# The last tiles of layer 1's chunks fetched row by row, with row numbers from registers

**Profiler page.** How to read it: one execution, slowest core, us unless ns; L and a number is a source line. 1 busy time by engine, 2 the same in 40 slices (tenths; PEclk the granted TensorE clock), 3 DMA queues, 4 the chain that set the end, 5 groups by cost and what they waited for, 6 DMA issues and landing times.

```text
span 1230.8 us, 22570 instructions
## 1 busy us (share of the span) xinstructions
PE 1002.4 (81%) x5501; PEld 745.6 (61%) x5501; DVE 1009.4 (82%) x3611; ACT 742.8 (60%) x1932; POOL 855.8 (70%) x868
## 2 busy tenths in 40 slices
PE   4689968988998779999999967777777677786776
PEld 3577947776777557777788745555455453343433
DVE  7999979999999997779777649899888776555554
ACT  6897739998899496555554369775788860000000
POOL 1687757777777677777777037777777777777774
PEclk7799969999899899999999979989999998868786
DMA  4411123333333436666666333333333333444443
GB/s 151 106 32 37 39 83 103 102 101 104 101 102 104 151 95 185 205 203 195 196 209 202 107 125 107 105 105 105 105 105 104 105 104 109 121 119 119 123 123 93
DMA packets 84148, 147.38 MB, mean 120 GB/s; under 512 B 17399, under 2 KB 58890, under 8 KB 84026
## 3 DMA queue, kind: packets, MB, share of 16 engines
q0 software_dynamic: 39936, 103.19, 30.5%
q1 hardware_dynamic: 44090, 42.75, 10.4%
HBM read 112.81 MB, written 32.99 MB: 118 GB/s over the span
## 4 chain that ended last, share of the span: by engine, by line
DVE 34%; PE 29%; POOL 11%; issue 10%; DMA 8%; ACT 5%; DVEq 1%; POOLq 0%; SPq 0%; ACTq 0%
PE bank L1283 14%; POOL rows L487 11%; PE bank L1398 11%; DVE x_sb L956 9%; DMA rows<-table,idx 7%; DVE oh_m L941 5%; DVE oh_t L889 5%; PE bank L1264 3%; DVE oh_p L877 3%; ACT oh_f L540 3%; DVE oh_f L882 2%; DVE oh_m L944 2%; DVEq L948 1%; DMA x_sb<-in_x_dram 1%; ACT x_sb L510 1%
## 5 line engine op out<-in xcount | busy, mean ns | idle before, releaser
L487 POOL DMA_INDIRECT rows<-table,idx x784 | 761.5, 971 | 305.9 <-issue 262.2
L1283 PE MATMUL bank<-rows,oh_m 128*128 x1808 | 620.5, 439 | 157.6 <-DMA rows<-table,idx 54.4
L1283 PEld LDWEIGHTS bank<-rows,oh_m 128*128 128x128 f32 x1808 | 316.9, 207 | 287.0 <-issue 261.9
L956 DVE TENSOR_TENSOR x_sb<-x_sb,bank 128x256 f32 x904 | 371.5, 411 | 7.3 <-PE bank L1283 5.7
L1264 PE MATMUL bank<-oh_t,oh_f 125*128 125x220 bf16 (+3 forms) x2450 | 318.0, 252 | 10.6 <-DVE oh_t L889 9.4
L540 ACT ACTIVATE oh_f<-oh_p,ew_part 125x128 bf16<-125x128 f16 x775 | 296.9, 687 | 47.8 <-DVE oh_p L877 47.6
L1264 PEld LDWEIGHTS bank<-oh_t,oh_f 125*128 125x128 f16 (+1 forms) x2450 | 258.7, 119 | 88.6 <-ACT oh_f L540 10.5
L540 ACT ACTIVATE oh_f<-oh_p,hi 125x128 f16<-125x128 f16 x400 | 269.9, 675 | 61.3 <-DVE oh_p L877 61.0
L540 ACT ACTIVATE oh_f<-oh_p,lo 125x128 f16<-125x128 f16 x400 | 271.1, 678 | 0.0
L889 DVE TENSOR_SCALAR oh_t<-iota_t,pos_t 125x220 bf16<-125x220 f16 (+3 forms) x730 | 203.4, 299 | 29.0 <-PE bank L1283 27.9
L944 DVE TENSOR_SCALAR oh_m<-iota_p,local 128x128 f32<-128x128 f32 x464 | 143.5, 309 | 74.6 <-PE bank L1283 73.4
(11 more groups left out here) (171 smaller groups left out, 645.3 us busy)
## 6 DMA issues: line engine op xcount, KB each, us to landing
table<-stage SPq DMA_DIRECT2D x100, 256.0 KB, 2.8
rows<-table,idx POOLq DMA_INDIRECT x784, 2.8
table<-stage SPq DMA_DIRECT2D x25, 128.0 KB, 1.7
x_sb<-in_x_dram SPq DMA_DIRECT2D x4, 768.0 KB, 11.7
x_sb<-in_x_dram SPq DMA_DIRECT2D x1, 3072.0 KB
out_dram<-rows SPq DMA_DIRECT2D x24, 128.0 KB
w_sb<-in_L_gnn_weight_dram SPq DMA_DIRECT2D x2, 1024.0 KB, 7.9
scattered<-pay,place POOLq DMA_INDIRECT x70
```

The costliest lines, as they stand in the source:

```text
L487: pool.indirect_dma_start(out=ring_rows(s)[:, g % RR, :], out_offset=None, in_=table[:, :], in_offset=bass.IndirectOffsetOnAxis(ap=idx[s % ...
L956: V.tensor_tensor(acc[:, ds(off, D)], acc[:, ds(off, D)], message_bank(s, t), ALU.add).then_inc(s_acc, 1)
L1283: TE.matmul(message_bank(m, t), oh_m[:, (MS[m] + t) % OR, :], rows_flat[m][:, ds(slot, D)], start=True, stop=True).then_inc(s_msg, 1)
```

**Timings so far.**

| | before |
|---|---|
| median of 3 runs | 1233.84 us |
| the profiled execution's own time | 1232.63 us |
| its span | 1230.8 us |
| PE, DVE, ACT, POOL busy | 81%, 82%, 60%, 70% |
| mean granted TensorE clock | 0.922 |
| DMA packets | 84148 |

**Task.**

```python
h = jnp.maximum(_layernorm(x), 0.0)
x = x + segment_sum((h @ W0)[src] * edge_weight[:, None], dst) + b0
h = jnp.maximum(_layernorm(x), 0.0)
xt = jnp.einsum('ni,rio->rno', h, W1)               # 8 relations
x = x + relu(segment_sum(xt[edge_type, dst], src) + b1)
```

**Patch.** The last 2, 2 and 6 tiles of chunks 2, 3 and 4 are no longer gathered by GpSimd. A second small product on TensorE gives the row numbers of these tiles, each tile along one partition, and VectorE casts them (`row_idx`). SyncE reads eight of them at a time into registers and starts one transfer of 1 KB for each row. ScalarE does so for the last three tiles of chunk 4. These tiles get ring slots in the old ring of layer 0 (`rows0`), so VectorE adds an offset to their steps' slot addresses. The finished blocks in `done` lie around those slots. SyncE fetches its rows ahead of all output stores.

```diff
--- before.py
+++ after.py
@@ -103,6 +103,17 @@
     READY = [ends(CH - 1, k) for k in range(NB)]
     NEED = [[t - min(k for k in range(NB) if t < ends(s, k)) for t in range(TS[s])] for s in range(NS)]
     assert all(0 <= b - a <= 1 for n in NEED for a, b in zip(n, n[1:])) and all(n[-1] == tg - 1 for n, tg in zip(NEED, TGS))
+    APART = (0, 0, 2, 2, 6)
+    BY_ACT = 3
+    SPARE = (10, 16)
+    SPLIT = [tg - n for tg, n in zip(TGS, APART)]
+    OWN = {GS[s] + SPLIT[s] + j: sum(APART[:s]) + j for s in range(NS) for j in range(APART[s])}
+    VALUES = 8
+
+    def landed(g):
+
+        return sum(k not in OWN for k in range(g % RR, g + 1, RR))
+
     RANK_UNIT = 32768
 
     Q = 32
@@ -252,9 +263,18 @@
         back = sb_over("x_sb", "back", [P, T, 2], f32)
         assert T * 8 <= 2 * D * 4
 
-        rows1 = sb_over("w1_hi", "rows1", [P, RR, D], f32)
         assert RR * D * 4 == 2 * KC * R * D * 4 and at["w1_sb"] == at["w1_hi"] + KC * R * D * 4
-        done = rows0[:, 0:NB, :]
+        apart_at = (at["rows"] - at["w1_hi"]) // 4
+        both_rings = sb_over("w1_hi", "both_rings", [P, apart_at + RR * D], f32)
+        row_idx = [sb("row_idx0", [max(APART), P], i32)]
+        row_idx += [sb_over("rows", f"row_idx{k}", [max(APART), P], i32, off=SPARE[1] * D * 4 + (k - 1) * P * 4)
+                    for k in (1, 2)]
+        assert all(SPARE[0] <= g % RR < SPARE[1] for g in OWN if g >= GS[NS - 1]) and SPARE[1] not in [g % RR for g in OWN]
+
+        def done(k):
+            return rows0[:, k if k < SPARE[0] else k + SPARE[1] + 1 - SPARE[0], :]
+
+        assert NB + SPARE[1] + 1 - SPARE[0] <= RR
         oh_m = sb("oh_m", [P, OR, P])
         oh_f0 = [sb_over("w1_hi" if k < 3 else "w1_sb", f"oh_f0_{k}", [EP, FR, P, G], f16 if k < 2 else bf16,
                          off=k % 3 * FR * P * G * 2) for k in range(5)]
@@ -297,8 +317,9 @@
         def index_tiles(s):
             return bank[SB[0]][:, 2 * P:2 * P + TGS[s]]
 
-        def ring_rows(s):
-            return rows1 if s >= CH else rows0
+        def ring(s, g):
+            slot = g % RR
+            return both_rings[:, slot * D:(slot + 1) * D] if s >= CH else rows0[:, slot, :]
 
         def table_bank(q):
             return bank[5 + q % 2]
@@ -383,11 +404,24 @@
         s_idxT = sem("s_idxT")
         s_idxtile = sem("s_idxtile")
         s_rows = [sem(f"s_rows{u}") for u in range(RR)]
+        s_rowidx = sem("s_rowidx")
+        s_apart = [sem(f"s_apart{i}") for i in range(len(OWN))]
         s_ohm = sem("s_ohm")
         s_msg = sem("s_msg")
         s_acc = sem("s_acc")
         s_final = sem("s_final")
         s_out = sem("s_out")
+
+        def row_by_row(q, engine, s, j):
+
+            g = GS[s] + SPLIT[s] + j
+            for p in range(0, P, VALUES):
+                _, got = nc.values_load_multi_w_load_instructions(
+                    row_idx[s - CH][j:j + 1, p:p + VALUES], engines=[engine], min_val=0, max_val=R * NP - 1,
+                    skip_runtime_bounds_check_because="row_idx holds row numbers of table1")
+                for v in range(VALUES):
+                    q.dma_start(both_rings[p + v:p + v + 1, apart_at + g % RR * D:apart_at + (g % RR + 1) * D],
+                                table1[ds(got[v], 1), :]).then_inc(s_apart[OWN[g]], 16)
 
         block = ctx.enter_context(nc.Block())
 
@@ -432,15 +466,22 @@
                     sp.wait_ge(s_bankfree, q + 1)
                     sp.dma_start(table1_rows[ds(row, P), 2 * g:2 * g + 2, :],
                                  stage1[:, q % SG, :].rearrange("p (r d) -> p r d", r=2)).then_inc(s_stored1[q % SG], 16)
+            for q in range(NB * G1 - SG, NB * G1):
+                sp.wait_ge(s_stored1[q % SG], 16 * (q // SG + 1))
+            sp.wait_ge(s_msg, MS[CH])
+            for s in range(CH, NS):
+                sp.wait_ge(s_rowidx, s - CH + 1)
+                for j in range(APART[s] - (BY_ACT if s == NS - 1 else 0)):
+                    row_by_row(sp, mybir.EngineType.SP, s, j)
             sp.wait_ge(s_tileoff, NS)
             for k in range(NB - 1):
                 _, (row,) = nc.values_load_multi_w_load_instructions(
                     done_row[0:1, k:k + 1], engines=[mybir.EngineType.SP], min_val=0, max_val=(NB - 2) * P,
                     skip_runtime_bounds_check_because="done_row holds block numbers times P, the last block's last")
                 sp.wait_ge(s_final, k + 1)
-                sp.dma_start(out[ds(row, P), :], done[:, k, :]).then_inc(s_out, 16)
+                sp.dma_start(out[ds(row, P), :], done(k)).then_inc(s_out, 16)
             sp.wait_ge(s_final, NB)
-            sp.dma_start(out[NFULL * P:N, :], done[0:NREST, NB - 1, :]).then_inc(s_out, 16)
+            sp.dma_start(out[NFULL * P:N, :], done(NB - 1)[0:NREST, :]).then_inc(s_out, 16)
             sp.wait_ge(s_out, 16 * NB)
 
         @block.gpsimd
@@ -474,7 +515,7 @@
             def gathers(s, table):
 
                 pool.wait_ge(s_index, s + 1)
-                for t in range(TGS[s]):
+                for t in range(SPLIT[s]):
                     g = GS[s] + t
                     if t % RF == 0:
                         before_t, m = t + RF - 1 - RR, s
@@ -485,7 +526,7 @@
                             pool.wait_ge(s_msg, MS[m] + min(TS[m] - 1, before_t + NB - 1) + 1)
                         pool.nop(nofuse=True)
                     pool.indirect_dma_start(
-                        out=ring_rows(s)[:, g % RR, :], out_offset=None, in_=table[:, :],
+                        out=ring(s, g), out_offset=None, in_=table[:, :],
                         in_offset=bass.IndirectOffsetOnAxis(ap=idx[s % 2][:, t:t + 1], axis=0),
                     ).then_inc(s_rows[g % RR], 16)
 
@@ -627,6 +668,10 @@
                                  .broadcast_to([P, NB // 2, D]), ACT.Copy).then_inc(s_agginit, 1)
             for m in range(CH, NS - 1):
                 phase(m)
+            act.wait_ge(s_msg, MS[CH])
+            act.wait_ge(s_rowidx, NS - CH)
+            for j in range(APART[NS - 1] - BY_ACT, APART[NS - 1]):
+                row_by_row(act, mybir.EngineType.Activation, NS - 1, j)
 
         @block.vector
         def _(dve):
@@ -833,6 +878,11 @@
                                         ALU.is_equal)
                     step(V.tensor_scalar(slot_off[k][:, 0:n_steps], slot_off[k][:, 0:n_steps], RR - 1, D.bit_length() - 1,
                                          ALU.bitwise_and, ALU.logical_shift_left))
+                    if APART[s]:
+                        in_ring0 = dec[1][0:1, 0:n_steps].bitcast(i32)
+                        step(V.tensor_scalar(in_ring0, step_tile[:, 0:n_steps], float(SPLIT[s]), float(apart_at),
+                                             ALU.is_ge, ALU.mult))
+                        step(V.tensor_tensor(slot_off[k][:, 0:n_steps], slot_off[k][:, 0:n_steps], in_ring0, ALU.add))
                     V.sem_inc(s_tileoff, 1)
 
             def positions(s, piece):
@@ -917,6 +967,8 @@
             def tile_index(s):
                 dve.wait_ge(s_idxtile, s + 1)
                 V.tensor_copy(idx[s % 2][:, 0:TGS[s]], index_tiles(s)).then_inc(s_index, 1)
+                if APART[s]:
+                    V.tensor_copy(row_idx[s - CH][0:APART[s], :], bank[SB[0]][0:APART[s], 0:P]).then_inc(s_rowidx, 1)
 
             def decode_local(s):
                 q = s % 2
@@ -1168,7 +1220,7 @@
                     got, own = agg_flat[:, ds(off, D)], x1_flat[:, ds(off, D)]
                 else:
                     got, own = agg1[:, k, :], x1_sb[:, k, :]
-                V.scalar_tensor_tensor(done[:, k, :], got, 0.0, own, ALU.max, ALU.add).then_inc(s_final, 1)
+                V.scalar_tensor_tensor(done(k), got, 0.0, own, ALU.max, ALU.add).then_inc(s_final, 1)
 
             steps_of_phase(NS - 1, summed=output)
             last_sums(NS - 1, output)
@@ -1246,6 +1298,11 @@
                     n = steps_of(s, h)
                     last = TE.matmul(index_tiles(s), idx_T[0:n, h, :], at_tile[s % 2][0:n, h, 0:TGS[s]],
                                      start=(h == 0), stop=(h == 1))
+                if APART[s]:
+                    for h in range(2):
+                        n = steps_of(s, h)
+                        last = TE.matmul(bank[SB[0]][0:APART[s], 0:P], at_tile[s % 2][0:n, h, SPLIT[s]:TGS[s]],
+                                         idx_T[0:n, h, :], start=(h == 0), stop=(h == 1))
                 last.then_inc(s_idxtile, 1)
 
             def sort_edges(s, kind):
@@ -1265,19 +1322,22 @@
                                      start=False, stop=False)
                 last.then_inc(s_sortfree, 1)
 
-            rows_flat = [ring_rows(s)[:, :, :].rearrange("p r d -> p (r d)") for s in range(NS)]
+            rows_flat = [rows0[:, :, :].rearrange("p r d -> p (r d)") if s < CH else both_rings[:, :] for s in range(NS)]
 
             def slots(s, t):
                 _, got = nc.values_load_multi_w_load_instructions(
```

(7 more changed lines are left out.)

**Forecast.** GpSimd's gathers, 1.25 us a tile, were taken to set layer 1's pace. Gains of 0.3, 2.5 and 1.7 us summed to 4.5 us, with 0.5 us taken off for stores and landings: 1229.8 us, range 1225.5 to 1239.

**Outcome.** The kernel now needs 1.6% more time.

The changed kernel takes 1253.96 us (median of 4 runs, 1253.49 to 1255.51), against 1234.2 us before in the same comparison (1233.79 to 1235.24). The ratio is 1.0163, with a 95% interval of 1.015 to 1.0176: slower by about 20 us, where 4 us less was forecast.

What follows compares the result with a forecast made beforehand.

Steps and rivals of the forecast that it cites:

- bunched stores and slower landings: At the end, output stores bunch up behind SyncE's rows and meet the last gathers; 0.5 us taken off the gain.
- GpSimd's issue sets the pace of layer 1: In layer 1 a gather tile costs GpSimd 1.25 us; ten tiles of 392 leave it, 12.5 us of issue.
- A row costs SyncE 0.4 to 0.45 us: On SyncE's queue, a 128-row store holds 332 ns; one row maybe less, plus register work: 0.4 to 0.45 us.
- The rows end near 1189 us: SyncE's 384 rows in chunk 4 take about 165 us from 1024, ending before their use near 1212 us.
- Strongest way to the other side: A row costs 0.55 us, SyncE's tiles last until 1235, stores follow: about 1248 us; chance of slower 0.23.
- The first boundary: Between chunks 2 and 3, GpSimd only waits for the next index, behind two more small matmuls; gain 0.3 us.
- The second boundary: Between chunks 3 and 4, the index is cast well before chunk 4's first gather, so both tiles count: 2.5 us.
- Six tiles at the end: In chunk 4, 7.5 us of issue goes, but PE and DVE still need some 5.8 us; 1.7 us won.
- near 0.77: Granted clock for twelve matmuls at the end, lasting 4.99 us, 0.83 us a step at two a step.

**Why the prediction was wrong.**

The main cause of the 20 us is SyncE's instruction queue in the last chunk. It needs 0.523 us for each of 384 rows, from 1028.2 to 1229.2 us, and 25 output stores wait behind them at 0.82 us each. With all but two of these stores left out, the kernel took 1241.22 us and not 1253.96 us: the stores' queue is 11 to 13 us (12.1 us in the traces of the changed kernel and the kernel before). The other part is PE's wait of 11.84 us for SyncE's last tile: from chunk 4's first gather to the last sum took 206.3 us and not 197.2 us, 9.1 us more. With two tiles of chunk 4 each on SyncE and ScalarE instead of three, both vanish and the kernel takes 1231.16 us, 0.16% less than the 1232.73 us of the kernel before. It is not the small transfers themselves: with all 1280 of them kept and only the row numbers loaded sixteen at a time, the last sum ended at 1224.5 us, and the kernel took 1243.22 us. The prediction took 0.5 us off for bunched stores and slower landings, and that is the term of its sum that failed.

Point by point:

- *GpSimd's issue sets the pace of layer 1, and ten tiles are 12.5 us of it.* Right. Its gathers still start 1.25 us apart, and from layer 1's first to its last there are now 484.6 us, against 494.0 us.
- *A row costs SyncE 0.4 to 0.45 us, from the 332 ns of a store and some register work.* This is the step that failed: it measured 0.523 us. The issue of the transfer (225 ns), its register operations and the steps between come to 0.41 us. The estimate gave no term to the load of the row numbers, 782 ns for eight with some more around it, or 0.11 us a row. ScalarE's transfers beside it did not slow it: for chunk 2, SyncE alone took 133.5 us for 256 rows, 0.52 us each. The Trainium skill, page "DMA: Bandwidth & Descriptors", section "Latency and other measured facts", gives about 600 ns as the floor of such a load. The traces go below it: 275 ns for one number (median), 782 ns for eight, 1230 ns for sixteen.
- *The rows end near 1189 us, ahead of their use near 1212 us, and the bunched stores and slower landings cost 0.5 us.* This was the second miss of the same step. The rows ended at 1229.2 us, behind their use. The only price at hand for a store was the 332 ns of its issue, and in a bunch each takes 0.82 us of the queue with its register load. In the kernel with sixteen numbers to a load, the rows took from 1026.0 to 1216.8 us and the last sum ended at 1224.5 us, so the stores' 20 us would have had to begin by about 1204 us. A row could then have cost some (1204 - 1026) / 384 = 0.46 us. By this estimate the forecast 0.43 us would have held; no run tried it. Slower landings were not seen: PE's waits for gathered rows in chunk 4 were 28.4 us, against 28.2 us before.
- *Strongest way to the other side: a row costs 0.55 us, SyncE's tiles last until 1235 us, the output stores follow, 1248 us.* This named the mechanism that came. It was sized too small at the end: it left 13 us after the last row, and even at 0.523 us a row there were 24 us, from 1229.2 to the span's end at 1253.6.
- *The first boundary gives 0.3 us.* It gave nothing: GpSimd waits 2.74 us for the next index, and chunk 3's first gather lies 137.3 us behind chunk 2's first (136.7 us with chunk 4 left to GpSimd), against 136.7 us before. That the index would bind was right.
- *The second boundary gives 2.5 us.* The distance from chunk 3's first gather to chunk 4's first went from 167.2 to 165.4 us, 1.9 us. Both boundaries give 1.3 us in the trace of the changed kernel and 1.9 us in that of the kernel with chunk 4 left to GpSimd, which gained about 1.0 us in time, against 2.8 us forecast.
- *Six tiles at the end give 1.7 us.* Not reached in the changed kernel, and 1 to 2 us where the rows are in time. With sixteen numbers to a load, from chunk 4's first gather to the last sum took 195.2 us, against 197.2 us before and 196.1 us with chunk 4 left to GpSimd. The clock is in this comparison: from 1219 to 1224 us TensorE was granted 0.58 of full speed on average before, between its two levels of 1.2 and 2.4 GHz, and 1.00, the 2.4 GHz level, in the other two. The prediction had put the last matmuls before at near 0.77, from rows of an earlier stretch. In time, two tiles each on SyncE and ScalarE beat chunk 4 left to GpSimd by 0.6 us, 1231.16 to 1231.72 us, and their runs overlap.

One thing stays open in part. Layer 1's first gather starts at 725.30 us in the trace before, and at 725.84 to 728.20 us in the five traces of changed kernels, up to 2.9 us later. The single-row transfers are not the reason, as they begin only after the last store of table1, and this store is already late: 720.6 to 723.0 us, against 719.8 us. About 0.7 us of it seems to be the change's own: from the copy of chunk 2's index (`idx_T`) to that store took 35.7 to 35.8 us in all five, against 35.1 us before, and the new matmuls for the row numbers take 0.69 us there. The rest, 0.1 to 2.5 us, is there before that copy and differs from trace to trace. With one trace of the kernel before, it can't be told from the spread of executions, whose times ran from 1229.95 to 1236.0 us. It is small beside the main result, but as large as what the good variants win.

**What to carry to other kernels.**

An engine that only issues transfers has a budget too. Count its time per transfer in full: the load of each register number, the register operations and the issue, not the issue alone. Then count what stands behind them in the same queue, and check when it can start. Work that is taken off the pacing engine near the end gains only what the engines behind it can catch up, here 1 to 2 us for 7.5 us of gathers, while it stakes the full lateness of whatever takes it over.

**What the runs showed of the hardware.**

- A 1 KB transfer of one partition holds SyncE's queue for 225 ns and ScalarE's for 213 ns, and a store of 128 partitions (128 KB) for 332 ns. Splitting one tile into 128 transfers costs the queue 67 us with its register loads.
- A register load from SBUF grows with the number of values: 275 ns for one, 782 ns for eight, 1230 ns for sixteen.
- The 1280 small transfers did not slow GpSimd: gathers started 1.25 us apart with SyncE and ScalarE both issuing, and PE's waits for the rows that GpSimd gathered were 49.9 us in layer 1, against 52.6 us before.
